# Weight loads on ScalarE's queue, weight preparation in one run, and FFN inputs, late queries and the last stage by token halves, in a fused two-layer kernel on 8 cores

### What is the reference?

```
x = x + xattn0(layernorm(x), ctx, q_w, q_b, kv_w, kv_b, proj_w, proj_b)   # 16 heads of 16
x = x + ffn0(layernorm(x), w_gate, w_up, w_down)      # silu(gate) * up, then down
x = x + xattn1(layernorm(x), ctx, mask, Wq, Wkv)      # no projection, masked queries
x = x + (clip(round(layernorm(x) / s), -127, 127) * s) @ (ternary - 1).T + bias
# fp4_linear(x, w) quantizes both operands along the last dim in blocks of 16:
scale = max(|x| over the block) / 6;  q = grid(|x| / scale) * sign(x) * scale
```

### Which lines change?

- Loads of `up`, `down`, `kv1`, `pj` and `pb` are issued by ScalarE's queue instead of SyncE's. The first query's two halves get a bank each, and ScalarE issues 5 of its 6 stack copies.
- The preparation of the three FFN weights is reordered on GpSimd and VectorE: the step for `down` stands before the last maxima of layer 0, and the transposes of `up` stand among the last pairs of layer 0's attention.
- The projection bias is a product of a row of ones with the bias row, accumulated in PSUM, instead of an addition on GpSimd. The last bias is added by VectorE.
- The FFN's input is quantized, transposed and multiplied by halves of 128 tokens; gate and up of batch 1 stand earlier in TensorE's list. Batch 1's queries of layer 1 and the last stage (integers, product, result, store) go by halves too.
- `GROUP` takes the place of `HALF` with the same value, and `LAG` stays 8.

```diff
@@ -108,7 +108,8 @@
         nat_t = sb("nat_t", [P, KC, C], I32)
         w_t = sb("w_t", [P, KC, C], F16)
         qb = sb("qb", [P, 2])
-        pb = sb("pb", [P, C])
+        pb = sb("pb", [1, C])
+        one_row = sb("one_row", [1, P])
...
@@ -225,14 +226,26 @@
                                                 start=(c == 0), stop=(c == 1))
                 filled(last, name)
 
-            def tokens(name, xT, w, rows, col):
+            def first_query():
+
+                for m in range(2):
+                    take_bank(pe, f"q00{m}")
+                    for c in range(2):
+                        last = nc.tensor.matmul(bank_of(f"q00{m}")[:, 0:N], w_q0[:, c, m * P:(m + 1) * P],
+                                                yT[0][:, c, :], start=(c == 0), stop=(c == 1))
+                    filled(last, f"q00{m}")
+
+            def tokens(name, xT, w, rows, col, bias=None):
 
                 take_bank(pe, name)
                 for t in range(T):
+                    if bias is not None:
+                        nc.tensor.matmul(bank_of(name)[:, t * C:(t + 1) * C], one_row[:, :], bias[:, :],
+                                         start=True, stop=False)
                     for c in range(2):
                         last = nc.tensor.matmul(bank_of(name)[:, t * C:(t + 1) * C],
                                                 xT[0:rows[c], c, t * P:(t + 1) * P], w[0:rows[c], c, col:col + C],
-                                                start=(c == 0), stop=(c == 1))
...
+            def project_t(b):
+
                 pe.wait_ge(sem(f"o_n_ready0{b}"), T)
                 transpose32(f"OX{b}", o_n[b])
+
+            def project(b):
+
+                pe.wait_ge(sem("loaded_pj"), 16)
+                pe.wait_ge(sem("loaded_pb"), 16)
+                pe.wait_ge(sem("one_row_set"), 1)
                 wait_read(pe, f"OX{b}")
-                tokens(f"PJ{b}", yT[b], w_pj, (P, P), 0)
-
-            def gate_up(b):
-                pe.wait_ge(sem(f"f_q_ready{b}"), 1)
-                transpose32(f"FT{b}", f_q[b])
-                wait_read(pe, f"FT{b}")
+                tokens(f"PJ{b}", yT[b], w_pj, (P, P), 0, pb)
+
...
+            def rows_t(name, src, t):
+
+                take_bank(pe, name)
+                for c in range(KC):
+                    last = nc.tensor.transpose(bank_of(name)[:, c * P:(c + 1) * P], src[:, t, c * P:(c + 1) * P],
+                                               ident[:, :])
+                filled(last, name)
+
+            def input_t(t, b):
+                pe.wait_ge(sem(f"f_q_ready{b}"), t + 1)
+                rows_t(f"FT{t}{b}", f_q[b], t)
 
             def gate_or_up(kind, t, c, b):
                 name = f"{kind}{t}{c}{b}"
@@ -361,6 +386,7 @@
                                lambda k: w_gu[:, k, col:col + GC], range(KC)), name)
 
             def gates_ups(t, b):
+                wait_read(pe, f"FT{t}{b}")
...
-            def integers_t(b):
-                pe.wait_ge(sem(f"l_x_ready{b}"), 1)
-                transpose16(f"XI{b}", [l_x[b][:, t, c * P:(c + 1) * P] for c in range(KC) for t in range(T)])
-
-            def linear(b):
+            def late_query(t):
+
+                pe.wait_ge(sem("Q_y1"), t + 1)
+                rows_t(f"QX1{t}", y[1], t)
+
+            def late_query_features(t):
+                pe.wait_ge(sem("loaded_q1"), 16)
+                name = f"q11{t}"
+                wait_read(pe, f"QX1{t}")
+                take_bank(pe, name)
+                for m in range(2):
+                    for c in range(KC):
+                        last = nc.tensor.matmul(bank_of(name)[:, m * P:(m + 1) * P], w_q1[:, c, m * P:(m + 1) * P],
+                                                yT[1][:, c, t * P:(t + 1) * P], start=(c == 0), stop=(c == KC - 1))
+                filled(last, name)
+
+            def integers_t(t, b):
+                pe.wait_ge(sem(f"l_x_ready{b}"), t + 1)
...
@@ -415,24 +455,23 @@
 
             pe.wait_ge(sem("ident_ready"), 2)
             keep_busy(64)
+            pe.wait_ge(sem("P_y0"), T)
+            transpose32("PX0", y[0])
             pe.wait_ge(sem("ctx_ones"), B)
             pe.wait_ge(sem("loaded_kv0"), 32)
             pe.wait_ge(sem("loaded_ctx0"), 16)
-            pe.wait_ge(sem("P_y0"), T)
-            transpose32("PX0", y[0])
             features("k00", w_kv0, ctxT[0], (CK + 1, CK))
             pe.wait_ge(sem("loaded_q0"), 16)
             wait_read(pe, "PX0")
-            features("q00", w_q0, yT[0], (P, P))
+            first_query()
             pe.wait_ge(sem("P_y1"), T)
             transpose32("PX1", y[1])
             pe.wait_ge(sem("loaded_ctx1"), 16)
             features("k01", w_kv0, ctxT[1], (CK + 1, CK))
-            attend(0, 0)
-            attend(0, 1)
             wait_read(pe, "PX1")
             features("q01", w_q0, yT[1], (P, P))
-            attend(0, 2)
+            for n in range(3):
+                attend(0, n)
             tokens("v00", ctxT[0], w_kv0, (CK + 1, CK), C)
             attend(0, 3)
             tokens("v01", ctxT[1], w_kv0, (CK + 1, CK), C)
...
+            weight_t(1, 1, 0)
+            attend(0, 19)
+            weight_t(1, 1, 1)
+            attend(0, 20)
+            project_t(0)
+            attend(0, 21)
             project(0)
             for n in range(22, 26):
                 attend(0, n)
-            weight(1)
             o_rows(0, 1)
+            weight(2)
+            input_t(0, 0)
+            gates_ups(0, 0)
+            project_t(1)
+            input_t(1, 0)
             project(1)
-            gate_up(0)
-            weight_t(2, 0, 0)
-            gate_or_up("G", 0, 0, 0)
-            weight_t(2, 0, 1)
-            gate_or_up("U", 0, 0, 0)
-            weight_t(2, 1, 0)
-            gate_or_up("G", 0, 1, 0)
-            weight_t(2, 1, 1)
-            gate_or_up("U", 0, 1, 0)
-            tokens("v11", ctxT[1], w_kv1, (CK, CK), C)
             gates_ups(1, 0)
             hidden_t(0, 0)
             down(0, 0)
-            gate_up(1)
+            input_t(0, 1)
             gates_ups(0, 1)
+            tokens("v11", ctxT[1], w_kv1, (CK, CK), C)
+            input_t(1, 1)
+            gates_ups(1, 1)
             hidden_t(1, 0)
             down(1, 0)
             features("k10", w_kv1, ctxT[0], (CK, CK))
-            gates_ups(1, 1)
             hidden_t(0, 1)
             query1(0)
             query1_features(0)
@@ -482,27 +523,29 @@
             features("k11", w_kv1, ctxT[1], (CK, CK))
             hidden_t(1, 1)
             down(1, 1)
+            late_query(0)
             pe.wait_ge(sem("o_bank_read"), 4)
-            keep_busy(24)
+            keep_busy(8)
+            late_query_features(0)
             attend(1, 0)
             keep_busy(8)
+            late_query(1)
             attend(1, 1)
-            query1(1)
+            late_query_features(1)
             attend(1, 2)
-            query1_features(1)
             for n in range(3, 7):
                 keep_busy(8)
                 attend(1, n)
-            for n in range(7, 19):
+            for n in range(7, 11 + LAG[1]):
                 attend(1, n)
             o_rows(1, 0)
-            for n in range(19, 26):
+            for n in range(11 + LAG[1], 18 + LAG[1]):
                 attend(1, n)
             o_rows(1, 1)
-            integers_t(0)
-            linear(0)
-            integers_t(1)
-            linear(1)
+            for b in batches:
+                for t in range(T):
+                    integers_t(t, b)
+                    linear(t, b)
 
         @block.sync
         def _(sp):
...
+
             def load_max(l, b, f):
                 wait_read(sp, f"M{l}{b}{f}")
+                g = GROUP[l]
                 for j in range(2):
                     row = j * HROW + SROW
-                    sp.dma_start(stack["q"][b][row:row + 2, f * HALF:(f + 1) * HALF, :],
...
@@ -549,20 +604,12 @@
             load("x1", xr[1][:, :, :], x[1].rearrange("(t p) c -> p t c", p=P))
             with nc.allow_non_contiguous_dma(reason="256 biases, once"):
                 load("qb", qb[:, :], q_b.rearrange("(c p) -> p c", p=P))
-            sp.wait_ge(sem("pad_zeroed"), 2)
             load("gate", nat["gate"][:, 0:IC - 1, :], w_gate[0:whole, :].rearrange("(c p) n -> p c n", p=P))
             load("gate", nat["gate"][0:I - whole, IC - 1, :], w_gate[whole:I, :])
             fill_stack("k", 0, 0)
             fill_stack("q", 0, 0)
-            load("up", nat["up"][:, 0:IC - 1, :], w_up[0:whole, :].rearrange("(c p) n -> p c n", p=P))
-            load("up", nat["up"][0:I - whole, IC - 1, :], w_up[whole:I, :])
             fill_stack("k", 0, 1)
             fill_stack("q", 0, 1)
-            load("kv1", w_kv1[0:CK, :, :], wkv1_t.rearrange("(c p) n -> p c n", p=CK))
-            sp.wait_ge(sem("down_padded"), 1)
-            load("down", nat["down"][:, :, 0:I], w_down.rearrange("(c p) n -> p c n", p=P))
-            load("pj", w_pj[:, :, :], proj_w.rearrange("(c p) n -> p c n", p=P))
```

(269 more changed lines are left out.)

185 lines of the change are left out of this document (102 added, 83 removed).

### What does the profiler show before the change?

How to read it: one execution, slowest core, us unless ns; L and a number is a source line. 1 busy time by engine, 2 the same in 40 slices (tenths; PEclk the granted TensorE clock), 3 DMA queues, 4 the chain that set the end, 5 groups by cost and what they waited for, 6 DMA issues and landing times.

```text
span 194.6 us, 2939 instructions; the slowest of 8 cores (192.0 to 194.6 us)
## 1 busy us (share of the span) xinstructions
PE 140.8 (72%) x1020; PEld 90.3 (46%) x1020; DVE 141.5 (73%) x269; ACT 69.6 (36%) x137; POOL 62.9 (32%) x87
## 2 busy tenths in 40 slices
PE   5791793096897777727996889987978579996412
PEld 5780561052344345515764658676755133342200
DVE  1558579999977148997898949788396995557571
ACT  2042021024798844402322221334111085888200
POOL 8412419999983314993000000100100000004040
PEclk9997599555799999675999999999979755799985
DMA  4948916940000000000000000102301100000003
GB/s 133 243 126 140 222 56 137 226 114 1 1 5 3 3 0 0 0 0 3 0 0 0 0 2 3 54 28 67 94 3 42 42 2 4 1 5 2 2 0 108
DMA packets 13089, 9.11 MB, mean 47 GB/s; under 512 B 2065, under 2 KB 12433, under 8 KB 13074
## 3 DMA queue, kind: packets, MB, share of 16 engines
q1 hardware_dynamic: 11872, 7.87, 16.1%
q10 hardware_dynamic: 1202, 1.05, 2.3%
HBM read 5.18 MB, written 0.52 MB: 29 GB/s over the span
## 4 chain that ended last, share of the span: by engine, by line
DVE 33%; issue 27%; PE 22%; ACT 6%; DMA 6%; POOL 2%; SPq 2%; ACTq 0%; DVEq 0%; POOLq 0%
PE banks L248 9%; DVE negmax L936 6%; DMA w_kv<-in_L_xattn_kv_b 4%; ACT probs L646 3%; PE banks L242 3%; PE banks L223 3%; SPq L531 2%; DVE grid L68 2%; DVE f L67 2%; PE banks L306 2%; DVE f L64 2%; DMA q_stack<-q_parts 2%; DVE small L61 2%; DVE f L66 1%; DVE f L65 1%
## 5 line engine op out<-in xcount | busy, mean ns | idle before, releaser
L936 DVE TENSOR_REDUCE negmax<-banks 128x2 f32<-128x512 f32 x64 | 39.6, 682 | 6.4 <-PE banks L270 6.4
L646 ACT ACTIVATE probs<-banks 128x512 f32<-128x512 f32 x64 | 33.9, 600 | 21.5 <-PE banks L287 21.3
L270 PE MATMUL banks<-k_stack,q_stack 48*128 48x256 f16 x128 | 15.7, 335 | 13.0 <-DMA q_stack<-q_parts 7.1
L248 PE MATMUL banks<-w_gu,f_qT 128*128 128x352 f32 x64 | 21.4, 482 | 0.7 <-ACT f_qT L594 0.7
L306 PE MATMUL banks<-probs,v_aug 128*32 128x256 f32 x256 | 19.7, 431 | 2.9 <-ACT probs L646 1.9
L774 POOL TENSOR_TENSOR rstd_Q<-var_eps_Q,minus_half 128x2 f32<-128x2 f32 x2 | 1.4, 688 | 49.5 <-DVE var_eps_Q L886 49.5
L287 PE MATMUL banks<-q_stack,k_stack 50*128 50x256 f16 x128 | 14.4, 320 | 2.7 <-DVE negmax L936 2.1
L248 PEld LDWEIGHTS banks<-w_gu,f_qT 128*128 128x128 f32 x64 | 12.4, 200 | 6.6 <-ACT f_qT L594 0.9
L270 PEld LDWEIGHTS banks<-k_stack,q_stack 48*128 48x128 f16 x128 | 5.6, 110 | 21.0 <-issue 18.1
L774 POOL TENSOR_TENSOR rstd_L<-var_eps_L,minus_half 128x2 f32<-128x2 f32 x2 | 1.4, 694 | 42.3 <-DVE var_eps_L L886 42.3
L800 POOL TENSOR_TENSOR wf<-wf 128x384 f32<-128x384 f32 x12 | 11.5, 991 | 9.6 <-DVE wf L928 9.6
(11 more groups left out here) (115 smaller groups left out, 242.1 us busy)
## 6 DMA issues: line engine op xcount, KB each, us to landing
k_stack<-k_parts SPq DMA_DIRECT2D x24, 64.0 KB, 2.4
q_stack<-q_parts SPq DMA_DIRECT2D x20, 64.0 KB, 2.4
nat_gate<-in_L_ffn_w_down SPq DMA_DIRECT2D x1, 704.0 KB, 7.9
nat_gate<-in_L_ffn_w_gate SPq DMA_DIRECT2D x1, 640.0 KB, 8.6
nat_up<-in_L_ffn_w_up SPq DMA_DIRECT2D x1, 640.0 KB, 5.7
xr<-in_x SPq DMA_DIRECT2D x2, 256.0 KB, 6.4
out<-y SPq DMA_DIRECT2D x2, 256.0 KB, 2.2
ctxT<-in_ctx ACTq DMA_DIRECT2D x2, 192.0 KB, 6.4
```

The lines of the kernel that those rows point to most:

```text
L248: last = nc.tensor.matmul(dst, a(c), b(c), start=(c == chunks[0]), stop=(c == chunks[-1]))
L270: last = nc.tensor.matmul(bank_of(name)[:, t * N:(t + 1) * N], stack["q"][b][rows, p, t * P:(t + 1) * P], stack["k"][b][rows, p, :], start ...
L646: read(nc.scalar.activation(probs[:, h % 8, :], bank_of(name), ACT.Exp, scale=SCALE), name)
L936: read(nc.vector.tensor_reduce(negmax[l][b][:, :, j, p], bank_of(name).rearrange("p (t k) -> p t k", t=T), AX_X, ALU.max, negate=True), name)
```

### How long did it take before?

| | us |
|---|---|
| median of 3 runs | 196.71 (196.25 to 196.81) |
| the profiled execution | 196.45 |
| its span on the slowest core | 194.6 (all cores 192.0 to 194.6) |
| PE busy | 140.8 (72%) |
| DVE busy | 141.5 (73%) |
| ACT busy | 69.6 (36%) |
| POOL busy | 62.9 (32%) |
| DMA in the chain that ended last | 6% of the span |

### Faster or slower?

Change in run time: +2.6%.

The changed kernel is slower: 203.12 us (median of 4 runs, 200.33 to 203.87) against 196.48 us (4 runs). The ratio of the runs is 1.0261, interval 1.0146 to 1.0376; two of the four runs of the changed kernel, in which one half of the chip got a lower clock, are left out of the ratio, not of the median (200.33 and 202.79 us remain). 188.2 us had been forecast.

The account below looks back on a forecast made before the run. No engine is full over the whole span; VectorE sets the pace in the FFN and most of layer 1's attention. Gains of 3, 4, 1.5, 3.5 and 1 less 3 and 1.5 make 8.5 us: 188.2 us, 183 to 194 (8 in 10).

Parts of the forecast that it names:

- 3 us of slip: End of layer 0's attention: down weight's scale and step ahead of the last maxima take some 5 us, 3 us reaching the end.
- waits on gate and up: Inside the FFN: 1.5 us allowed as a gain from shorter waits on the gate and up products.
- The strongest way to the other side: Layer 0's tail slips 8 us or more behind weight passes awaiting GpSimd, FFN gives nothing back: 199 us; slower 0.06.
- TensorE's new order, held up at its head, gives nothing back: FFN, part of the case for 199 us: TensorE's reordered list, delayed at its start, yields no gain.
- Contention with GpSimd: Batch 0's FFN input quantization: with little of GpSimd beside it, about 3 us gained over nine passes.
- Narrower passes: VectorE's passes by halves: about 1.5 us lost in more fixed time.
- Earlier start: Seam before the FFN: starting on the first half early and moving two weight passes out gains an estimated 4 us.
- Queries: Two query waits: 1.5 us back at the start and 2 us in layer 1, out of 2.03 and 2.17 us.
- Last stage: Last chain, halved: shorter wait of 1.79 us and 0.75 us behind it, about 1 us gained with the smaller store.

### Why was the prediction wrong?

**The main cause: one move in TensorE's list.** The forecast was 8.5 us faster; the kernel came out 2.6% slower. The change puts the 16 gate and up products of batch 1's second token half ahead of the transposes and the down product of batch 0's second half. With that move undone and everything else of the change kept, the kernel took 192.77 us, a ratio of 0.9815 to the kernel before, where the whole change had 1.0261. The same move alone in the kernel before took it from about 196.5 to 202.37 us, ratio 1.028.

In the median spans of the cores, 8.5 us less had been forecast and 2.8 us more came out, 11.3 us apart. The move accounts for 7.0 of them (196.2 us with it, 189.2 us without). The other terms make up the rest: without the move the FFN gave back 3.8 us where the sum had 7.0, and the first projection came 3.3 us late where the sum had 1.5 (3 us of slip less 1.5 us for the first queries), while layer 1 and the last stage gave 0.7 us more than their 3.

**The step that failed.** The prediction gave the FFN "1.5 us for waits on gate and up" as a gain. The second half of the FFN, from the first down product of batch 0 to the last of batch 1, lost 5.6 us (26.8 to 32.4 us, median of the cores); with the move undone it took 25.4 us, 1.4 us less than before, so the gain came without the move. The sum put the price of the move at nothing: it looked at when TensorE could have the gate and up products ready, and not at what stood behind them in its list. It costs twice:

- *The order.* The products take 5.0 us. In the changed kernel VectorE had the hidden rows of batch 0's second half ready at 114.5 us, but their transposes ran only at 121.8 us, and VectorE then waited 3.60 us for the down product.
- *The bank.* Seven banks go round in the order in which TensorE's list names them, and a bank is taken again only when its last reader is done. With the four gate and up banks moved ahead of three others and the keys' one, the next transposes of batch 1 are the seventh fill behind an up product that VectorE reads only after the second down product, the normalized query and the keys. TensorE stood 2.98 us at them, while VectorE in turn waited for what that TensorE work leads to. Reading the two products earlier, with TensorE's list unchanged, brought the ratio from 1.0261 down to 1.0021 (197.08 us). In the medians of the cores it won 3.0 of the 6.9 us that undoing the move wins at the first down product of batch 1; the other 3.9 us are the order and what was left of the half clock, which no run took apart.

Behind that wait the granted clock of TensorE was 0.50 instead of 1.00, that is 1.2 instead of 2.4 GHz, and eight query products took 3.75 us on each of the eight cores; with the move undone it stayed at 1.00 and they took 1.97 us. So behind a wait of 3 us these products alone cost 1.8 us more, and the keys of batch 1, next in line, made VectorE wait 4.12 us. The Trainium skill, "TensorE: Matmul & The Clock Gate", section "What's actually happening", has the clock at one of these two levels according to how busy TensorE has been; the trace agrees: 1.00 up to the wait, 0.50 behind it.

**The strongest way to the other side was named, but with the wrong mechanism.** It had the whole tail of layer 0 slip by 8 us and the FFN give nothing back, 199 us. The tail slipped by 4.4 us from the first maxima to the first projection (3.4 us net of the 1.0 us won ahead of them), where the sum allowed for 3 us. Even that slip was not what made the kernel slow: with it left in and the FFN order put back, the kernel was 1.9% faster than before. "TensorE's new order, held up at its head, gives nothing back" was near the truth, but that way, too, had a gain stay away and not a loss, and the loss in the second half of the FFN was 5.6 us.

**The slip of layer 0.** It came from the weight preparation ahead of the last maxima and the up weight's transposes among the last pairs. On top of the restored FFN order, moving these into the gaps behind (the down weight's step behind the first output rows) brought the first projection from 73.4 to 66.3 us and the whole from 192.77 to 189.79 us, although the slowest core's clock was no higher there (0.58 against 0.61). Five of the eight cores were granted 0.66, and up to some 2 of the 7.1 us may come from that. Between the two parts, the preparation and the transposes, the runs did not tell. The bias product adds to it: its two products ahead of the first projection take 0.67 and 0.69 us, and without them the first projection came 1.6 us earlier. A product of one row costs about what a full one does: 

```profile
71.66 0.67 PE L243 MATMUL banks<-pb,one_row 1*128 1x256 f32 x2
72.26 1.13 PE L246 MATMUL banks<-w_pj,yT 128*128 128x256 f32 x4
```

These are the changed kernel's: 0.67 us for the two instructions of one bias product and 1.13 us for four of the projection, so some 0.3 us for each instruction of 256 columns, with 1 row or with 128. The Trainium skill, "TensorE: Matmul & The Clock Gate", section "Step-by-step: what each phase is for", states of the weight load that the number of rows does not matter; the trace shows it for the product as well.

**The gains, term by term.**

- *Contention with GpSimd, 3 us forecast.* Batch 0's input was quantized in 8.9 us before, in 3.8 and 3.4 us by halves after. The pass that had taken 1.36 us beside GpSimd took 0.42 us for half the width. The direction and size were right, but 1.7 us net, as the narrower passes ate the rest.
- *Narrower passes, 1.5 us of loss forecast.* Batch 1's input, free of GpSimd both times, went from 5.1 to 6.7 us. That is 1.6 us for one batch, so an estimated 3 us for both: the term was half of what it should have been.
- *Earlier start, 4 us forecast.* Batch 0's hidden products did start at 86.7 us instead of 96.0, but batch 1's projection went from 87.4 to 94.9 us: the work changed places on an engine that was full. All of it from the first projection to the first down product took 39.3 us instead of 41.8, so 2.5 us where the sum had 5.5 (3, 4 and less 1.5).
- *Queries, 1.5 and 2 us forecast.* Both waits went. That the large loads are issued by another queue was not tried by itself. The first maxima came 1.0 us earlier, which the slip of layer 0 swallowed; in layer 1 the stretch from the last down product to the first output rows went from 32.3 to 30.2 us, 2.1 us.
- *Last stage, 1 us forecast.* From the third output rows to the end 12.8 us before, 11.6 us after: 1.2 us.

In the medians of the cores the sum closes: +3.4 - 2.5 + 5.6 - 2.1 - 0.4 - 1.2 = +2.8 us (193.4 to 196.2), the 0.4 being between the two batches' output rows. The timed difference is larger, as it goes by the slowest core, and the changed kernel's cores lie further apart (194.0 to 198.5 us against 192.0 to 194.6).

### What carries over to other kernels?

Where buffers go round in the order of one engine's list, moving a block of work earlier moves every later fill to another buffer: for each fill behind the moved block, look up which reader frees its buffer and where that reader stands in its own list. Work brought forward on a full engine gains only what somebody waits for; price what it pushes back before pricing what it readies. When a large change comes out slower, put back the one block whose waits stand in the trace: here that alone turned 2.6% slower into 1.9% faster.

### What did the runs show of the hardware?

- A wait of TensorE of 2.98 us in the middle of a busy stretch was followed by half the granted clock over eight products, 3.75 us instead of 1.97 on each of the eight cores. With a wait of 1.14 us at this place they took 2.81 to 3.65 us; with one of 0.90 us, 1.97 us on all eight.
- VectorE's passes with a GpSimd operation beside them took about double and more in the kernel before: 1.36 against 0.69 us for a pass with two inputs of 512 columns, 1.10 against 0.43 us for one with a single input, while the reduction took 0.69 us both times. The Trainium skill, "SBUF — State Buffer", section "SBUF: two separate sides", has the two engines share a port pair that one of them holds for a whole instruction, where VectorE's pass has two SBUF inputs or uses both ports; the rows agree with such a wait, but no run here took GpSimd's work away by itself to show it.
- A float32 instruction with a single row and 256 columns took as long as one with 128 rows, 0.3 us, and the four bias products (eight instructions) went with 1.2 to 1.7 us of the kernel's time.
